# A GNN kernel of four message-passing layers: the engines' programs of its five fused stages in another order, and scaled score rows by DMA

## What was changed

In all five stages the calls stand in another order in the loops of VectorE, ScalarE and TensorE. In t2a, t2b and t3a `finish` of a unit now stands ahead of `upper` three units on; in t1b the statistics of a unit are taken at the end of its own step and no longer at the start of the next; in t2b the joined row is split ahead of the normalising, and Exp stands behind the weight copies. The score vectors of the next layer are turned at a later step. In t2a and t3a ScalarE writes a second row of scores times 0.2, and two DMAs a head bring both rows back; GpSimd's multiplication is gone. The diff leaves out the new semaphores, the staging slice, the `out` call by chunks, t2a's order (as t3a's) and two moves in TensorE's programs.

```diff
@@ -1504,21 +1505,24 @@
                 ins_.then_inc(self.row_ready, 1)
                 if self.H > 1:
                     act.wait_ge(self.rows_turned, 1)
-                    act.activation(self.staging(), ps[0:2 * self.H, ACC0 * BANK:ACC0 * BANK + NP], ACT.Copy
+                    act.activation(self.staging(), ps[0:self.H, ACC0 * BANK:ACC0 * BANK + NP], ACT.Copy
                                    ).then_inc(self.rows_saved, 1)
+                    if self.fifths > 1:
+                        act.wait_ge(self.rows_saved, 1)
+                        act.activation(self.s_row_fifth[0:self.H, 1], self.staging(), ACT.Copy, scale=0.2
+                                       ).then_inc(self.rows_saved, 1)
             def exps(self, act, u):
                 if u >= self.U:
                     return
-                h, i = divmod(u, T)
-                if i == 0 and h and self.fifths == 1:
-                    act.wait_ge(self.row_in[h % 2], 16 * ((h + 1) // 2))
-                    act.wait_ge(self.logit_up, u)
-                    act.activation(self.s_row_fifth[:, 0], self.s_row[:, h % 2], ACT.Copy, scale=0.2
-                                   ).then_inc(self.row_ready, 1)
                 act.wait_ge(self.logit_done, u + 1)
                 act.activation(self.logit[:, u % 2], self.logit[:, u % 2], ACT.Exp, bias=self.peak[:, u % 2:u % 2 + 1],
                                scale=-1.0, accum_out=self.denom[:, u:u + 1]).then_inc(self.expd, 1)
+                h, i = divmod(u + 1, T)
+                if i == 0 and h < self.H and self.fifths == 1:
+                    act.wait_ge(self.row_in[h % 2], 16 * ((h + 1) // 2))
+                    act.activation(self.s_row_fifth[:, 0], self.s_row[:, h % 2], ACT.Copy, scale=0.2
+                                   ).then_inc(self.row_ready, 1)
             def highs(self, act, u):
                 if u >= self.U:
...
@@ -1543,7 +1547,11 @@
                 if u >= self.U:
                     return
                 h, i = divmod(u, T)
-                v.wait_ge(self.row_ready, h + 1)
+                if h == 0 or self.fifths == 1:
+                    v.wait_ge(self.row_ready, h + 1)
+                elif i == 0:
+                    v.wait_ge(self.row_in[h % 2], 16 * ((h + 1) // 2))
+                    v.wait_ge(self.fifth_in[h % 2], 16 * ((h + 1) // 2))
                 if u >= 2:
                     v.wait_ge(self.turned, NG * (u - 1))
                 v.scalar_tensor_tensor(out=self.logit[:, u % 2], in0=self.s_row[:, h % 2], scalar=self.d_most[:, h, i:i + 1],
...
@@ -1601,31 +1609,35 @@
                     sp.wait_ge(self.logit_done, u - self.ring + 1)
                 sp.dma_start(self.logc[:, u % self.ring], self.logc_rows[:, u % T]).then_inc(self.logc_in[u % self.ring], 16)
-            def load_rows(self, sp, first=None):
-                for u in range(self.ring if first is None else first):
+            def load_row(self, sp, h):
+                sp.dma_start(self.s_row[:, h % 2], over_partitions(src_rows_d[h])).then_inc(self.row_in[h % 2], 16)
+                if self.fifths > 1:
+                    sp.dma_start(self.s_row_fifth[:, h % 2], over_partitions(src_rows_d[8 + h])
+                                 ).then_inc(self.fifth_in[h % 2], 16)
+
+            def load_rows(self, sp):
+                for u in range(self.ring):
                     self.load_logc(sp, u)
                 if self.H > 1:
-                    sp.wait_ge(self.rows_saved, 1)
-                    sp.dma_start(src_rows_d[0:self.H, :], self.staging()[0:self.H]).then_inc(self.rows_out, 16)
-                    sp.wait_ge(self.rows_out, 16)
-                    sp.dma_start(self.s_row[:, 1], over_partitions(src_rows_d[1])).then_inc(self.row_in[1], 16)
+                    n = min(self.fifths, 2)
+                    sp.wait_ge(self.rows_saved, n)
+                    sp.dma_start(src_rows_d[0:self.H, :], self.staging()).then_inc(self.rows_out, 16)
+                    if n == 2:
+                        sp.dma_start(src_rows_d[8:8 + self.H, :], self.s_row_fifth[0:self.H, 1]
+                                     ).then_inc(self.rows_out, 16)
+                    sp.wait_ge(self.rows_out, 16 * n)
+                    self.load_row(sp, 1)
             def load_unit(self, sp, u):
                 h, i = divmod(u, T)
                 if i == 2 and 2 <= h + 1 < self.H:
                     sp.wait_ge(self.logit_up, h * T)
-                    sp.dma_start(self.s_row[:, (h + 1) % 2], over_partitions(src_rows_d[h + 1])
-                                 ).then_inc(self.row_in[(h + 1) % 2], 16)
+                    self.load_row(sp, h + 1)
                 self.load_logc(sp, u + self.ring)
             def pool_rows(self, pool):
                 pool.dma_start(self.bias[:], over_partitions(self.bias_d)).then_inc(self.bias_in, 16)
-                for h in range(1, self.H) if self.fifths > 1 else ():
-                    pool.wait_ge(self.row_in[h % 2], 16 * ((h + 1) // 2))
-                    pool.wait_ge(self.row_ready, h)
-                    pool.tensor_scalar(self.s_row_fifth[:, h % 2], self.s_row[:, h % 2], 0.2, None,
-                                       ALU.mult).then_inc(self.row_ready, 1)
         class Banks:
...
@@ -2249,16 +2261,17 @@
                             for k in range(2 * u, min(2 * u + 2, lin.KT)):
                                 lin.act_weights(act, k)
                             att.exps(act, u + 2)
-                            if u >= 1:
-                                norm.guess(act, u - 1)
                             take_row(u - 1, 0)
-                            out(u - 2)
+                            out(u - 2, 0)
+                            norm.guess(act, u)
+                            out(u - 2, 1)
                             take_row(u - 1, 1)
-                        norm.guess(act, T - 1)
-                        out(T - 2)
+                        out(T - 2, 0)
+                        out(T - 2, 1)
                         take_row(T - 1, 0)
                         take_row(T - 1, 1)
-                        out(T - 1)
+                        out(T - 1, 0)
+                        out(T - 1, 1)
                     @block.vector
                     def _(v):
...
@@ -2303,19 +2316,18 @@
                             att.greatest(v, u)
                         att.low(v, 0)
                         for u in range(T):
-                            chain(u - 1)
                             att.low(v, u + 1)
-                            for k in range(2 * u, min(2 * u + 2, lin.KT)):
-                                lin.v_weights(v, k)
                             bias_row(u)
                             att.upper(v, u + 2)
                             att.greatest(v, u + 2)
                             affine(u - 1)
+                            for k in range(2 * u, min(2 * u + 2, lin.KT)):
+                                lin.v_weights(v, k)
                             if 2 * u + 2 == lin.KT:
                                 lin.v_score_weights(v)
                             split(u - 1, 0)
+                            chain(u)
                             split(u - 1, 1)
-                        chain(T - 1)
                         affine(T - 1)
                         split(T - 1, 0)
                         split(T - 1, 1)
...
@@ -2513,12 +2525,13 @@
                                 lin.pe_products(pe, n, [c])
                         att.spread(pe)
-                        lin.pe_att(pe)
                         att.turn(pe, 0)
                         for s in range(U + 4):
                             if s < U:
                                 att.turn(pe, s + 1)
                                 att.sums(pe, s)
+                            if s == FIRST_F - 2:
+                                lin.pe_att(pe)
                             for f in turned_now(s):
                                 lin.pe_turn_weights(pe, f)
                             n = s - LAST_HEAD
...
@@ -2552,21 +2565,21 @@
                         att.highs(act, 0)
                         for s in range(U + 4):
                             att.highs(act, s + 1)
-                            att.exps(act, s + 2)
                             if s < join.KT:
                                 join.act_weights(act, s)
                             for f in turned_now(s):
                                 lin.act_turned(act, f)
                             n = s - LAST_HEAD
-                            if 0 <= n - 3 < T:
-                                norm.guess(act, n - 3)
                             take_join(n - 1, 0)
+                            att.exps(act, s + 2)
                             out(n - 4, 0)
                             take_join(n - 1, 1)
                             out(n - 4, 1)
                             out(n - 4, 2)
                             take_row(n - 3, 0)
                             take_row(n - 3, 1)
+                            if 0 <= n - 2 < T:
```

(35 more changed lines are left out.)

## What the kernel has to compute

```python
def gat_layer(x, W, att_src, att_dst, bias, src, dst, heads, out_ch, concat):
    n = x.shape[0]
    h = (x @ W.T).reshape(n, heads, out_ch)
    a_src = jnp.einsum('nhc,hc->nh', h, att_src)
    a_dst = jnp.einsum('nhc,hc->nh', h, att_dst)
    e = a_src[src] + a_dst[dst]
    e = jax.nn.leaky_relu(e, NEG_SLOPE)
    m = jax.ops.segment_max(e, dst, num_segments=n)
    ex = jnp.exp(e - m[dst])
    denom = jax.ops.segment_sum(ex, dst, num_segments=n)
    alpha = ex / (denom[dst] + EPS)
    msg = alpha[:, :, None] * h[src]
    out = jax.ops.segment_sum(msg, dst, num_segments=n)
    if concat:
        out = out.reshape(n, heads * out_ch)
    else:
        out = out.mean(axis=1)
    return out + bias
...
x = _layernorm(x + _L0_gnn_ref(x, ...), axis=-1)
x = _layernorm(x + _L1_gnn_ref(x, ...), axis=-1)
x = _layernorm(x + _L2_gnn_ref(x, ...), axis=-1)
x = _layernorm(x + _L3_gnn_ref(x, ...), axis=-1)
```

## Baseline

| | |
|---|---|
| median of 3 runs | 2952.16 us (2951.42 to 2956.53) |
| profiled execution, its span | 2943.65 us, 2941.9 us |
| busy: TensorE, VectorE, ScalarE, GpSimd | 2456.2, 1664.9, 1041.5, 186.2 us |
| t1b, granted clock from 1500 to 1700 us | 0.81, 0.86, 0.90, 0.86 in each 50 us |
| t3a, 2450 to 2500 us | TensorE 47.54, VectorE 48.24, ScalarE 37.14, GpSimd 4.75 us busy; clock 1.00 |
| t3b, 2850 to 2900 us | TensorE 37.91, VectorE 33.91, ScalarE 17.37 us busy; clock 0.95 |
| TensorE waiting for the `finish` that writes x (line 1592), whole kernel | 33.4 us in 15 waits, longest 3.5 |
| TensorE waiting for the score vectors of the next layer (t2b; t3a) | 10.7; 8.6 us |
| t3a, one Exp of ScalarE, mean | 1370 ns |

### One profiled run, no edit

How to read it: one execution, slowest core, us unless ns; L and a number is a source line. 1 busy time by engine, 2 the same in 40 slices (tenths; PEclk the granted TensorE clock), 3 DMA queues, 4 the chain that set the end, 5 groups by cost and what they waited for, 6 DMA issues and landing times. The chain is left out here.

```text
span 2941.9 us, 41281 instructions
## 1 busy us (share of the span) xinstructions
PE 2456.2 (83%) x15637; PEld 1613.4 (55%) x15637; DVE 1664.9 (57%) x3170; ACT 1041.5 (35%) x1706; POOL 186.2 (6%) x116
## 2 busy tenths in 40 slices
PE   2799798886886999849967788986789989999877
PEld 1344344553443555426644448985655478887544
DVE  7777344434244777593255438855533279995365
ACT  3323211112212333332122326645433257774233
POOL 0000000000000000023200001000000001110000
PEclk7899899997998999969988999998899999999998
DMA  1111201202103000020050006414300055551110
GB/s 55 57 54 40 103 22 44 78 15 96 57 1 122 10 9 0 29 68 1 0 184 18 1 1 204 156 42 150 115 10 1 1 203 182 195 193 59 60 58 32
DMA packets 52420, 200.53 MB, mean 68 GB/s; under 512 B 6037, under 2 KB 8577, under 8 KB 52138
## 3 DMA queue, kind: packets, MB, share of 16 engines
q1 hardware_dynamic: 50170, 188.94, 18.5%
q0 software_dynamic: 2096, 9.47, 1.0%
HBM read 176.75 MB, written 21.64 MB: 67 GB/s over the span
## 5 line engine op out<-in xcount | busy, mean ns | idle before, releaser
L1492 PE MATMUL ps<-feat,t3a_pt_hi 128*128 128x128 f32 x1600 | 191.7, 275 | 0.0
L1492 PEld LDWEIGHTS ps<-feat,t3a_pt_hi 128*128 128x128 f32 x1600 | 185.0, 192 | 0.0
L391 PE MATMUL ps<-hot_src,hot_dst 128*128 128x512 f16 (+1 forms) x612 | 121.9, 350 | 46.9 <-DVE hot_src L283 46.9
L1297 PE MATMUL ps<-slots,t1a_pt_hi 128*128 (+1 forms) x400 | 152.1, 380 | 0.0
L1298 PE MATMUL ps<-slots,t1a_pt_hi 128*128 (+1 forms) x400 | 152.1, 380 | 0.0
L1299 PE MATMUL ps<-slots,t1a_pt_lo 128*128 (+1 forms) x400 | 152.0, 380 | 0.0
L1549 DVE SCALAR_TENSOR_TENSOR t3a_logit<-t3a_s_row,t3a_d_most,t3a_s_row_fifth 128x1280 f32<-128x1280 f32 x80 | 137.2, 1716 | 3.0 <-PE ps L1473 2.2
L1492 PE MATMUL ps<-feat,t2a_pt_hi 128*128 128x192 f32 x800 | 137.1, 327 | 0.0
L1530 ACT ACTIVATE t3a_pt_hi<-ps 128x512 f32<-128x512 f32 (+1 forms) x240 | 109.2, 527 | 59.4 <-PE ps L1473 58.8
L1492 PEld LDWEIGHTS ps<-feat,t2a_pt_hi 128*128 128x128 f32 x800 | 129.6, 191 | 0.0
L1473 PE MATMUL ps<-ident,t3a_logit 128*128 128x128 f32 x800 | 105.9, 281 | 20.0 <-ACT t3a_logit L1520 19.9
(11 more groups left out here) (426 smaller groups left out, 5967.0 us busy)
## 6 DMA issues: line engine op xcount, KB each, us to landing
t3a_logc<-bare_d SPq DMA_DIRECT2D x80, 640.0 KB, 3.9
t2a_logc<-logc_d SPq DMA_DIRECT2D x40, 640.0 KB, 4.0
t2b_logc<-logc_d SPq DMA_DIRECT2D x20, 640.0 KB, 4.6
bare_d<-logs SPq DMA_DIRECT2D x10, 640.0 KB, 2.9
logc_d<-logs SPq DMA_DIRECT2D x10, 640.0 KB, 4.4
logc<-logc_d SPq DMA_DIRECT2D x10, 640.0 KB, 12.1
t1b_logc<-logc_d SPq DMA_DIRECT2D x10, 640.0 KB, 6.0
t3b_logc<-bare_d SPq DMA_DIRECT2D x10, 640.0 KB, 4.6
```

Source lines behind the costliest of these rows:

```text
L391: mm = pe.matmul(ps[:, a:z], hot_dst[:, k], hot_src[:, k, a:z], start=False, stop=False, skip_group_check=True)
L1297: pe.matmul(into, pt_hi[:, r, k], h_hi(k, h, a, z), start=(k == 0), stop=False)
L1492: mm = pe.matmul(into, self.pt_hi[:, r, k], self.part_hi(k, h, a, z), start=first, stop=last)
```

## Measured

Faster: a run takes 2.8% less time than it did.

The changed kernel takes 2872.59 us (median of 4 runs, 2864.67 to 2875.5) against 2954.35 us before in the same comparison: the ratio is 0.9716, interval 0.9689 to 0.9744, or about 82 us less. The profiled execution took 2864.67 us.

The account below looks back on a forecast made before the run. TensorE, waiting for VectorE's in-order program, was taken to pace the wide stages, VectorE the 80-unit stage. Terms -55 - 20 - 15 - 4 + 28 = -66 us gave 2886 us, range 2835 to 2935, 0.88 faster.

Parts of the forecast that it names:

- GpSimd's multiplication: In the 80-unit stage: GpSimd no longer writing the scaled row gives back 7 x 2.67 = 19 us over seven heads.
- First normed stage (t1b): First stage: 55 us gained from TensorE's waits for normalised row (45.4) and accumulator (8.2), part from a higher clock.
- Stage of 80 small units (t3a): Loop grows from 3.5 to 4.15 us per unit, costing 44 us, clock 3; 28 us slower net of GpSimd's 19.
- Score vectors later: Loading the next layer's score vectors at a later step gives some 4 us.
- Joined stage: In t2b: splitting ahead of normalising attacks 26.8 us of waits, Exp behind weight copies costs; 15 us gained net.
- the split's credit: In t2b: splitting the joined row ahead of normalising attacks 26.8 us of TensorE's waits.
- Last stage: Fourth layer norm's stage (t3b): 25.2 us of accumulator waits mostly go, 20 us gained.
- the strongest case for slower: 80-unit loop at 4.5 us, plus 50 net; joined stage loses 20, first gains only 30: about 2990 us; slower 0.09.

## Review

### Why the prediction was right in sign and size, and which of its steps were not

- **The main cause.** The change makes the kernel 82 us faster because in three stages, those with a layer norm, engines no longer stand in their own program behind somebody else's wait. A few calls moved in the kernel before, and nothing else, took it from 2954.3 to 2825.4 us: the root of the norm (ScalarE's Ln and Exp) ahead of the attention unit's Exp in all three stages; in the joined stage (t2b) Exp behind ScalarE's weight copies, with the scaled row's copy; in the last stage (t3b) VectorE's split of the attention weights (`low`) behind the row maximum of a later unit (`greatest`). The forecast counted none of these moves as a gain. The largest wait among them was VectorE's for the root, 101 us in the three stages and 6.8 after: the root stood behind an Exp that itself waited for VectorE's row maximum. The full change takes 2872.6 us since it also lengthens the two plain attention stages; with VectorE's old order put back in these two it took 2801.3.
- **First normed stage (t1b): right in size, in part by another cause.** The forecast was 55 us, from TensorE's 45.4 us of waiting for the normalised row and 8.2 us for the accumulator, and a higher clock; what was to free the row was VectorE's earlier statistics. The stage went from 279.9 to 229.3 us, 50.6: 38.3 us of waits, 12.8 us of busy time, with the mean clock at 0.90 after 0.87. With the root alone moved it was 236.2 us, with all but the root moved 253.7. So either brings a good part, and the root, which the forecast did not name, the larger one.
- **Stage of 80 small units (t3a): right in mechanism.** The forecast had a loop over two units through sums, `finish` (division by the row's sum), `upper` (the leaky ReLU of a later unit), `greatest` and Exp, 4.15 us a unit where it was 3.5; the trace shows 4.11 and 4.53 in turn, 4.32 on the mean. With the old order put back into the changed kernel the stage fell from 461.4 to 412.4 us: the order costs 49.0 us, against 44 to 47 forecast. The size comes out by two errors that offset each other: some 60 units lost 0.82 us each, where 68 at 0.65 were reckoned.
- **GpSimd's multiplication: a quarter too large, and a loss beside it left out.** The forecast gave back 7 x 2.67 = 19 us, one slow VectorE instruction for each of seven heads. Six of the seven writes slowed VectorE in the running loop, and TensorE stood 2.46 us behind five of them and 2.19 behind one, 14.5 us. With the old order and the scaled rows by DMA these waits are gone, but the stage is only 10.6 us shorter, as its first 12 units took 4.1 us longer, at a lower clock. That VectorE sets the pace in this stage holds only where it was slowed: between those places TensorE works without a gap at 3.50 us a unit, in the kernel before too.
- **Score vectors later: not seen as a gain.** The forecast was 4 us. TensorE's waits for them, 10.7 us in t2b and 8.6 in t3a, are gone, but at the same places it now stands 9.0 and 6.1 us for its first Exp (3.0 and 1.4 before). No run moved them alone, so what they are worth is open.
- **Stage of 40 units (t2a): left out.** The forecast had no term for the second attention stage, which got the same order. It grew from 224.7 to 242.5 us, and with the old order back it was 223.9. VectorE's wait for TensorE's sums grew there from 19.5 to 31.5 us, and TensorE's for Exp from 7.2 to 16.6. This omission cost the sum 18 us.
- **Joined stage: wrong sign on one step.** The forecast credited the split ahead of normalising with TensorE's 26.8 us of waits, counted Exp behind the weight copies as a cost, and came to 15 us net. The stage gained 49.4: 18.9 by the root alone (363.0 to 344.1), 24.1 more by Exp behind the copies (to 320.0), 6.4 by the rest. So Exp behind the copies is a gain: VectorE had waited 18.0 us for weight copies that stood behind an Exp, and this wait is gone. The 26.8 us fell to 8.4 with the root alone moved, and to 10.7 with splitting ahead and the other new orders but the root late, so the split's credit was not wrong, but another move earns it too. How much the swap of split and normalising adds to an early root is open, at most 7 us in one run.
- **Last stage: right direction, too small.** The forecast was 20 us from 25.2 us of accumulator waits; measured 33.3, of which 8.1 us is TensorE's busy time, at a clock of 0.93 after 0.90. It takes two moves together: the early root alone gave 164.8 us (163.2 before), the new split place with a late root 143.4, both 129.9.
- **The sum.** 66 us less was forecast and 82 measured, 79.1 between the two spans. The joined and the last stage gave 47.7 us more than credited; against that stand 17.8 us for the forgotten stage, 10.4 more in the small-unit stage (38.4 where 28 stood), 4.4 less in the first, and 4 for the score vectors, which lie in the stages already; 2.0 us came ahead of the stages. The errors largely cancelled: that the sum came near is in good part luck, and says less than its terms.

Against the strongest case for slower, the 80-unit loop did stretch nearly as far as feared (4.32 us; feared 4.5), but the joined stage gained and the first stage gave back what its waits had promised.

### What to carry to other kernels

When TensorE waits for an engine that is half idle, look at what stands ahead of the releasing instruction in that engine's own program: each idle stretch there names the next engine, and the end of the chain is often a short call placed behind a long wait, as two tiny activations were here behind Exp. Removing one such call can merely pass the wait to the next one in line, so try moves together as well as alone: the early root was worth nothing in the last stage until `low` was moved too. In a stage of short units, sum up the loop that leads from one unit's sums to the transposes two units on before moving a waiting instruction ahead of a free one; here that move cost 67.6 us over two stages, half of the 133.3 us that the other moves had won.

### What the runs showed of the hardware that was not expected

ScalarE loads a table before Ln and again before the Exp that follows, so a root of 2 x 0.20 us takes nearly 3 us; the 30 Ln of the kernel before had 30 loads of 1.283 us on their line alone. The Trainium skill, page "ScalarE: Activation LUTs", section "What ACT_TABLE_LOAD costs", gives about 1283 ns for the load and about 1380 ns of draining besides; the trace agrees with the first, and shows no second: Ln begins at 2846.45, 0.01 us after the end of its load at 2846.44. The same page, section "Table sets: the hidden batching unit", says that one set holds both exp and ln; here each of the pair is loaded for anew, and no run tried it otherwise.

In the kernel before, the `upper` instruction of VectorE that took 4.21 us from 2468.27 lay under a GpSimd write of 4.75 us that began at 2466.85, and ended 0.88 us after the end of that write; with GpSimd's writes gone all 80 took 1.540 to 1.553 us. The Trainium skill, page "SBUF — State Buffer", section "SBUF: two separate sides", has the two engines lock a shared pair of ports against each other for a whole instruction; the rows agree in that the upper does not end before the write, though its last 0.88 us are less than the 1.54 that a whole one takes.

The granted clock takes part in every such change. In the three normed stages, where TensorE's waits shrank, its busy time for the same instructions shrank too, by 12.8 us in t1b with the clock from 0.87 to 0.90. It was not so in t3a with the old order put back: 15.0 us less of waits (33.5 to 18.5), 4.8 more of busy time, the clock at 0.98 after 0.99. And the same code met different clocks in different executions (0.77 and 1.00 in one stretch of 25 us), so the time of a stage that idles much, read from one execution, is uncertain by some 6 us.
